# Four more products on TensorE ahead of each wait for the marks of a quad of edges

## The chip, the cores and the metric

The kernel runs on one core of one Trainium2 chip. The metric is the device time of one execution in microseconds (us), as the median of several runs. The engines are PE (TensorE: matmuls), DVE (VectorE), ACT (ScalarE), POOL (GpSimd) and SP (SyncE, which here issues DMAs). Each works through its own list of instructions in order, and they wait for each other by semaphores.

## The reference: what is computed

Four graph layers in a row over 1250 nodes with 1024 features and 20000 edges, sorted by destination. In each, `h = relu(layernorm(x))`, and the layer's result is added to `x`.

```
L0: W = zeros(1024,1024).at[src, dst].add(edge_weight);  x + h @ W.T + bias
L1: two layers  h @ W_self + mean_of_neighbours(h) @ W_neigh + b
L2: relu(segment_sum((h @ W)[src] * norm, dst) + b), with self loops
L3: eight relations: sum over r of mean_r(h) @ weight[r], + h @ root + bias; then a gate
```

For L0 the edge weights of equal (src, dst) pairs have to be summed into one entry of a 1024 x 1024 table, for L1 and L2 the edges of equal pairs have to be counted into a 1280 x 1280 table of adjacency counts.

## The kernel before, in words

**The loop over quads (the change is here).** The edges lie as columns of 128; four columns are a quad, and there are 40 quads (`QUADS`). A scatter that adds must not meet the same address twice in one step, so equal edges of a quad are found and summed first. Each edge has a key that is unique for its (src, dst) pair. For each quad:

- ACT `spread` (L847) makes `diag`: four 128 x 128 identities scaled by the keys of the four columns.
- PE `cast` (L1044) multiplies all ones with `diag`: an f32 product of 512 columns, shown as two matmul records, which puts the 512 keys in every partition. ACT `copy_row` (L856) copies that to `key_row`.
- DVE `mark` (L1339) compares `key_row` with the keys of its own four columns (four instructions at L1345, into `same`) and makes `before`, the equal edges that come earlier (L1349). It then raises `same_ready`.
- PE `sum_equal` (L1051) waits for `same_ready` and makes 20 small products: 16 of `same` with 5 columns of `values` and 4 of `before` with one column. `values` holds ones and the edge's weight in three bf16 parts.
- DVE `take_sums` (L1351) reads the sums, writes the summed weight, the count and the two table indices (`idx`) of the quad's edges.

PE's order in the loop (L1197 to L1205) is cast of quad q + 1, then sums of quad q. DVE's order is marks of q + 1, then take of q. `cast`, `diag`, `key_row`, `same` and the sums have two buffers each. The first cast stands ahead of the loop, and the last two calls of `sum_equal` behind it.

**What is beside the loop.** POOL scatters each quad into the weight table as soon as its indices are there (`scatter`, L779): first 33 quads into `wtab`, then all 40 into the adjacency table `atab`, then the last 7 into `wtab` (`wsum_tail`), four indirect DMAs a quad; then 157 steps into `edge_tab` (L802). SP loads `x`, clears the tables at the pace of POOL's scatters (L581), then loads rows of `wtab` (L606) once the quads that touch them have landed.

**What comes after the loop.** DVE makes edge codes and the moments of `x`; ACT normalises; PE transposes h (`turn`) and multiplies it with the weight table in four passes over its rows (`edge_group`, `PASSES`). Products are done with a high and a low part of h and of the weights: three fp32r matmuls of 512 columns per piece. Then come the groups of L1 (`wide_group`: 24 matmuls each) and, once `self0` and `neigh0` are done, the sums by destination: ten destination tiles of two halves, 20 products each (`sum_counts`, L1171), for which SP loads the two adjacency tables' tile (`counts_raw` at L627, `land` at L630; `land` has one buffer) and DVE adds them (`counts`, L1528). L2 and L3 follow in the same way.

All matmuls are recorded under the helper's line L1042, so they are told apart by their tiles.

Of the kernel before, what the change touches and what calls it, by code (L numbers as in the profile page):

```python
# [172 lines left out]
COUNTS_AT = [(5, 7), (2, 6), (2, 6)]  # L173
ADD_COUNTS_AT = [(8, 9), (5, 8), (5, 8)]
LAST_ROWS = EDGE_COLS - P


def weights_at(group):
# [8 lines left out]
def build(nc, x, src, dst, etype, eweight, b0, self0, neigh0, b10, self1, neigh1, b11, gcn, b2, rel,  # L187
# [23 lines left out]
    with ctx:  # L211
# [15 lines left out]
        def sem(name):  # L227
            return ctx.enter_context(nc.semaphore(name))
# [36 lines left out]
        def prep(name, shape, dt):  # L265
            size = 2 if dt == BF16 else 4
            for d in shape[1:]:
                size *= d
            t = place(name, shape, dt, at[0])
            at[0] += -(-size // 32) * 32  # L270
            return t
# [40 lines left out]
        values = prep("values", [P, EDGE_COLS * 2 * COLS], BF16)  # L312
# [10 lines left out]
        ones_b = prep("ones_b", [P, P], BF16)  # L323
# [73 lines left out]
        banks = [ctx.enter_context(nc.psum_tensor(f"bank{i}", [P, 512], FP32)) for i in range(8)]  # L397
# [7 lines left out]
        consts = sem("consts")  # L405
# [4 lines left out]
        keys_ready = sem("keys_ready")  # L410
# [120 lines left out]
        def taken(use):  # L531

            if use in ACC_NO:
                return acc_done, ACC_NO[use]
            group = use[1]
            (name, _, half), n = BLOCKS[group // TILES], group % TILES
            if name in Y_OF:
                return (y1_lo if half else y_copied), TILES * Y_OF[name] + n + 1
            if name == "root":
                return acc_step, ADD_NO["root", group]  # L540
            if name == "gate_u":
                return z_taken, group - GATE_U + 1
            return evicted, staged(group) + 1
# [27 lines left out]
        def _(sp):  # L571
# [122 lines left out]
            for group in range(EDGE_GROUPS, GATE_U + 1):  # L694
                q, n = divmod(group, TILES)
                name, _, half = BLOCKS[q]
                if group in SUMS_AT:
                    sums(SUMS_AT[group])
# [61 lines left out]
        def _(pool):  # L760
            pool.memset(rows_i[0:LAST_ROWS, 1, :, :], 2000).then_inc(consts, 1)
            pool.memset(rows_f[0:LAST_ROWS, 1, 3, :], 0.0).then_inc(consts, 1)
            pool.memset(zeros[:, :], 0.0).then_inc(consts, 1)
# [76 lines left out]
        def _(act):  # L840
# [62 lines left out]
            def take(group):  # L903
                (name, _, half), n = BLOCKS[group // TILES], group % TILES
                r, bank = ROWS[n], bank_of("group", group)
                if name in ("rel", "gate_x"):
                    i = staged(group)
                    act.wait_ge(group_done, done_no(group))
                    if i >= STAGE_SLOTS:
                        act.wait_ge(stage_stored[i % STAGE_SLOTS], 16 * (i // STAGE_SLOTS))  # L910
                    if i == 0:
                        act.wait_ge(tail_done, TILES)
                    nc.scalar.activation(stage[0:r, i % STAGE_SLOTS, :], bank[0:r, :], ACT.Copy).then_inc(evicted, 1)  # L913
                if name not in Y_OF:
                    return
                a = Y_OF[name]
                act.wait_ge(group_done, done_no(group))
                if half == 0:
                    if a == 0:
                        act.wait_ge(acc_done, ACC_NO["group", first_group("neigh0") - 1])  # L920
                        act.wait_ge(edges_placed, 1)
                    if a == 1:
                        act.wait_ge(acc_done, ACC_NO["group", group - TILES])
                    if a == 2:
                        act.wait_ge(y0_lo, TILES + n + 1)
                    nc.scalar.activation(y_raw[0:r, n, :], bank[0:r, :], ACT.Copy).then_inc(y_copied, 1)
                    return
                nc.scalar.activation(strip(hT_hi, 0, n), as_strip(bank[0:r, :]), ACT.Copy).then_inc(y1_hi, 1)
                act.wait_ge(y_copied, TILES * a + n + 1)
                nc.scalar.activation(strip(hT_lo, 0, n), as_strip(y_raw[0:r, n, :]), ACT.Copy).then_inc(y0_hi, 1)  # L930
# [109 lines left out]
        def _(pe):  # L1040
            def mm(o, l, r, start, stop, **kw):
                return nc.tensor.matmul(o, l, r, start=start, stop=stop, **kw)  # L1042

            def cast(q, b):  # L1044

                pe.wait_ge(diag_ready, q + 1)
                if not isinstance(q, int) or q:
                    pe.wait_ge(row_ready, q)
                mm(cast_bank[b][:, :], ones_f[:, :], diag[:, b, :, :].rearrange("p j c -> p (j c)"), True, True).then_inc(cast_done, 1)

            def sum_equal(q, b):  # L1051

                pe.wait_ge(same_ready, q + 3)
                if not isinstance(q, int) or q:
                    pe.wait_ge(idx_ready, q + 1)
                for c in range(4):
                    sums = stat_bank[b][:, COLS * c:COLS * c + COLS]
                    for j in range(4):
                        last = mm(sums, same[:, b, P * (4 * j + c):P * (4 * j + c + 1)],
                                  values[:, bass.ds(COLS * (2 * (4 * q + j) + (1 if j < c else 0)), COLS)], j == 0, j == 3)  # L1060
                        if j == 0:
                            mm(sums[:, 0:1], before[:, b, c, :], values[:, bass.ds(COLS * (2 * (4 * q + c) + 1), 1)], False, False)
                last.then_inc(stat_done, 1)

            def turn_edges():

                for i, (bank, at_col, rows) in enumerate(((edges_bank, 0, 0), (edges_bank, EDGE_COLS, 1), (types_bank, 0, 2), (edge_w_bank, 0, 3))):
                    if i == 0:
                        pe.wait_ge(rows_ready, 1)
                        pe.wait_ge(consts, 5)  # L1070
                    if i == 3:
                        pe.wait_ge(edges_in, 16 * 12)
                    mm(bank[:, at_col:at_col + P], rows_f[:, 0, rows, :], ident_f[:, :], True, True, is_transpose=True)
                    last = mm(bank[:, at_col + P:at_col + EDGE_COLS], rows_f[0:LAST_ROWS, 1, rows, :],
                              ident_f[0:LAST_ROWS, 0:LAST_ROWS], True, True, is_transpose=True)
                    if i > 0:
                        last.then_inc(edges_turned, 1)
# [117 lines left out]
                mm(bank[:, :], one_hot[:, i % SPLIT_SLOTS, :], split[:, i % SPLIT_SLOTS, 1, :], False, second == 1).then_inc(summed, 1)  # L1195

            turn_edges()  # L1197
            cast(0, 0)
            with pe.Fori(0, QUADS // 2 - 1) as i:
                for b in range(2):  # L1200
                    cast(2 * i + b + 1, 1 - b)
                    sum_equal(2 * i + b, b)
            cast(QUADS - 1, 1)
            sum_equal(QUADS - 2, 0)
            sum_equal(QUADS - 1, 1)  # L1205
            count_quads()
            for f in range(KF):
# [39 lines left out]
        def _(dve):  # L1247
# [20 lines left out]
            V.tensor_copy(rows_f[:, 0, 0:3, :], rows_i[:, 0, :, :])  # L1268
            V.tensor_copy(rows_f[0:LAST_ROWS, 1, 0:3, :], rows_i[0:LAST_ROWS, 1, :, :]).then_inc(rows_ready, 1)
            dve.wait_ge(consts, 6)  # L1270
# [495 lines left out]
```

## Time and profile before

| | |
|---|---|
| Median of 3 runs | 2701.66 us (2697.03 to 2708.05) |
| The profiled execution | 2702.76 us |
| its span, first to last instruction | 2701.0 us |
| PE busy | 2541.9 us, 94% |
| DVE, ACT, POOL busy | 47%, 29%, 50% |
| Mean granted TensorE clock | 0.946 of full speed |
| Chain that ended last | PE 85%, DVE 7%, DMA 5% |

The page of the profile divides the span into 40 slices of 67.5 us; a digit is a busy share in tenths, and in the line PEclk the clock that TensorE was granted, in tenths of its full 2.4 GHz. TensorE has two levels here, 1.0 and 0.5 of that. The chain of waits follows the work that ended last back through what released each step. The timeline lists instructions in order of time, equal neighbours merged. A matmul's recorded time contains a tail that overlaps the next one, so pitches are taken from start to start.

### The profile page before, as it was taken

How to read it: one execution, taken by the hardware profiler on the slowest of the kernel's cores; microseconds unless marked ns; L12 is line 12 of the kernel's file. 1: busy time of each engine (PE TensorE's matmuls, PEld its weight loads, DVE VectorE, ACT ScalarE, POOL GpSimd, SP SyncE). 2: the span in 40 equal slices, each digit the busy share in tenths (PEclk: the TensorE clock that was granted, in tenths of full speed). 3: DMA queues.
4: the chain of work that ended last, by engine and by line, in shares of the span. 5: the costliest groups of instructions: out<-in, count | busy, mean ns of one | idle time of the engine just before them, and what ended most of it. 6: DMA issues, size and time to landing. Idle time of an engine off the chain costs nothing.

```text
span 2701.0 us, 32317 instructions
## 1 busy us (share of the span) xinstructions
PE 2541.9 (94%) x11598; PEld 1996.9 (74%) x11598; DVE 1265.8 (47%) x2433; ACT 782.4 (29%) x1372; POOL 1360.8 (50%) x1078
## 2 busy tenths in 40 slices
PE   6859799996999999999999999999999999999798
PEld 3337587784788787887788888877878788777586
DVE  6776767331331254255100110245444456777775
ACT  4542131120211213212211211333333334445442
POOL 5888788886777000000577500243444425666576
PEclk6559899998999999999999999999999999999799
DMA  6663533348421252263422322455555545566743
GB/s 199 165 123 35 97 52 58 62 82 101 74 57 32 79 172 83 78 222 131 152 79 85 103 81 77 143 158 164 160 158 163 160 147 165 171 195 207 185 131 121
DMA packets 186516, 331.52 MB, mean 123 GB/s; under 512 B 73144, under 2 KB 74024, under 8 KB 186374
## 3 DMA queue, kind: packets, MB, share of 16 engines
q1 hardware_dynamic: 102038, 236.92, 27.9%
q0 software_dynamic: 84160, 92.68, 17.9%
q8 instruction: 86, 1.41, 0.2%
q14 instruction: 56, 0.46, 0.1%
q10 hardware_dynamic: 176, 0.06, 0.0%
HBM read 241.10 MB, written 88.44 MB: 122 GB/s over the span
## 4 chain that ended last, share of the span: by engine, by line
PE 85%; DVE 7%; DMA 5%; issue 1%; ACT 1%; POOL 0%; DVEq 0%; ACTq 0%; SPq 0%; POOLq 0%
PE bank L1042 85%; DMA land<-atab 3%; DVE wide L1472 1%; DVE same L1345 1%; DVE partial L1446 1%; DVE split L1619 1%; DMA raw<-in_L_gnn_weight 1%; DVE acc L1603 1%; DMA raw<-in_L_gnn_W_neigh 0%; DVE acc L1516 0%; DVE counts L1528 0%; ACT key_row L861 0%; ACT wide L901 0%; DVE hT_lo L1463 0%; DVE before L1349 0%
## 5 line engine op out<-in xcount | busy, mean ns | idle before, releaser
L1042 PE MATMUL bank<-wide,hT_hi 128*128 128x512 f32 (+1 forms) x5440 | 1712.4, 396 | 44.1 <-DVE wide L1472 37.8
L1042 PEld LDWEIGHTS bank<-wide,hT_hi 128*128 128x128 f32 (+1 forms) x5440 | 1006.9, 187 | 284.8 <-DVE wide L1472 28.9
L1042 PE MATMUL bank<-wide,hT_lo 128*128 128x512 f32 (+1 forms) x2720 | 1069.3, 393 | 0.0
L823 POOL DMA_INDIRECT msg<-ytab,row_r x352 | 404.4, 1149 | 619.7 <-DVE split L1619 374.0
L1042 PEld LDWEIGHTS bank<-wide,hT_lo 128*128 128x128 f32 (+1 forms) x2720 | 508.8, 187 | 119.9
L1472 DVE TENSOR_TENSOR wide<-raw,wide 128x512 fp32r<-128x512 f32 x272 | 186.5, 703 | 517.8 <-ACT wide L901 517.7
L913 ACT ACTIVATE stage<-bank 128x512 f32<-128x512 f32 (+1 forms) x180 | 107.7, 598 | 676.6 <-PE bank L1042 669.0
L957 ACT ACTIVATE split<-msg,inv_r 128x512 fp32r<-128x512 f32 x352 | 247.5, 719 | 167.3 <-PE bank L1042 143.2
L788 POOL DMA_INDIRECT atab<-cnt_a,idx x157 | 265.1, 1689 | 55.2 <-issue 55.2
L1603 DVE TENSOR_TENSOR acc<-bank,acc 128x512 f32 x176 | 121.7, 691 | 321.0 <-PE bank L1042 320.1
L1619 DVE SCALAR_TENSOR_TENSOR split<-msg,inv_r,split 128x512 fp32r<-128x512 f32 x352 | 262.2, 745 | 12.0 <-ACT split L957 12.0
L788 POOL DMA_INDIRECT wtab<-wsum,idx x132 | 218.2, 1653 | 61.7 <-issue 38.4
L1042 PE MATMUL bank<-split,one_hot 128*128 128x512 f32 x704 | 231.7, 414 | 13.0 <-DVE split L1619 13.0
L901 ACT ACTIVATE wide<-raw 128x512 fp32r<-128x512 f32 x272 | 164.0, 622 | 250.0 <-DMA raw<-in_L_gnn_W_neigh 109.9
L812 POOL DMA_INDIRECT inv_r<-inv_tab,inv_at x176 | 174.0, 988 | 95.6 <-issue 56.1
L807 POOL IOTA iota_ri<- 128x128 int32 x1 | 0.2, 233 | 381.5 <-DVE acc L1550 381.5
L802 POOL DMA_INDIRECT edge_tab<-edge_code,edge_pos x157 | 161.2, 1027 | 50.6 <-issue 50.6
L1042 PE MATMUL bank<-hT_lo,counts 128*128 128x512 f32 (+1 forms) x600 | 148.6, 403 | 33.0 <-DVE counts L1528 31.7
L1042 PEld LDWEIGHTS bank<-split,one_hot 128*128 128x128 f32 x704 | 134.6, 195 | 53.2 <-DVE split L1619 19.9
L1042 PEld LDWEIGHTS bank<-hT_lo,counts 128*128 128x128 f32 (+1 forms) x600 | 114.5, 192 | 63.7 <-issue 36.6
L1042 PE MATMUL bank<-hT_hi,counts 128*128 128x512 f32 (+1 forms) x600 | 142.8, 392 | 0.0
L1463 DVE TENSOR_TENSOR hT_lo<-bank,hT_hi 128x512 fp32r<-128x512 f32 (+2 forms) x144 | 81.6, 589 | 119.5 <-ACT hT_hi L893 119.5
(192 smaller groups left out, 1642.6 us busy)
## 6 DMA issues: line engine op xcount, KB each, us to landing
ytab<-stage SPq DMA_DIRECT2D x144, 256.0 KB, 2.8
raw<-in_L_gnn_weight SPq DMA_DIRECT2D x128, 256.0 KB, 5.2
counts_raw<-atab SPq DMA_DIRECT2D x30, 640.0 KB, 4.7
land<-atab SPq DMA_DIRECT2D x30, 640.0 KB, 6.3
x<-acc SPq DMA_DIRECT2D x27, 512.0 KB, 5.0
atab<-zeros SPq DMA_DIRECT2D x20, 640.0 KB, 4.4
wtab<-zeros SPq DMA_DIRECT2D x2, 4096.0 KB, 17.7
raw<-wtab SPq DMA_DIRECT2D x32, 256.0 KB, 4.6
```

What stands on the lines that cost most here:

```text
L788: pool.indirect_dma_start(out=tabs[j], out_offset=bass.IndirectOffsetOnAxis(ap=idx[:, m, t:t + 1], axis=0), in_=val[:, t - first_col:t - f ...
L802: pool.indirect_dma_start(out=edge_tab, out_offset=bass.IndirectOffsetOnAxis(ap=edge_pos[:, t:t + 1], axis=0), in_=edge_code[:, t:t + 1], ...
L812: pool.indirect_dma_start(out=inv_r[:, t:t + 1], out_offset=None, in_=inv_tab, in_offset=bass.IndirectOffsetOnAxis(ap=inv_at[:, t:t + 1], ...
L823: pool.indirect_dma_start(out=msg[:, i % MSG_SLOTS, :], out_offset=None, in_=ytab[half], in_offset=bass.IndirectOffsetOnAxis(ap=row_r[:, t ...
L901: nc.scalar.activation(wide_of(j, 0), raw_of(j), ACT.Copy).then_inc(wide_hi, 1)
L913: nc.scalar.activation(stage[0:r, i % STAGE_SLOTS, :], bank[0:r, :], ACT.Copy).then_inc(evicted, 1)
L957: nc.scalar.activation(split[:, i % SPLIT_SLOTS, 0, :], msg[:, i % MSG_SLOTS, :], ACT.Copy, scale=inv_r[:, t:t + 1]).then_inc(split_hi, 1)
L1042: return nc.tensor.matmul(o, l, r, start=start, stop=stop, **kw)
L1463: V.tensor_tensor(hT_lo[:, f, cols], turn_bank[unit % 3][:, 0:WIDTH[c]], hT_hi[:, f, cols].bitcast(FP32), ALU.subtract).then_inc(turned_lo, 1)
L1472: V.tensor_tensor(wide_of(j, 1), raw_of(j), wide_of(j, 0).bitcast(FP32), ALU.subtract).then_inc(wide_lo, 1)
L1603: V.tensor_tensor(into, banks[6 + pair % 2][:, :], into, ALU.add).then_inc(acc_step, 1)
L1619: V.scalar_tensor_tensor(out=split[:, at_slot, 1, :], in0=msg[:, i % MSG_SLOTS, :], scalar=inv_r[:, t:t + 1], in1=split[:, at_slot, 0, :]. ...
```

## The change

`FILL` is 4. Ahead of each wait of `sum_equal` for the marks, PE makes four bf16 products of an all-ones 128 x 128 (`ones_b`) with the first 512 columns of `values`, into bank 2, which nothing reads before it is written again. Since these read `ones_b` and `values`, PE waits for both (`consts` 10, `keys_ready` 1) once, ahead of the first cast; bank 2 held the turned edge weights, which DVE has read before it raises `keys_ready`. No semaphore is raised by the new products. There are 40 calls, so 160 products.

```diff
+FILL = 4
...
+            def keep_busy():
+
+                for _ in range(FILL):
+                    mm(banks[2][:, :], ones_b[:, :], values[:, 0:512], True, True)
+
             def sum_equal(q, b):
 
+                keep_busy()
                 pe.wait_ge(same_ready, q + 3)
...
             turn_edges()
+            pe.wait_ge(consts, 10)
+            pe.wait_ge(keys_ready, 1)
             cast(0, 0)
             with pe.Fori(0, QUADS // 2 - 1) as i:
```

## Rows read from the trace of the kernel before

**Rows 1.** The page, its 40 slices: granted TensorE clock in tenths.

```profile
PEclk6559899998999999999999999999999999999799
```

**Rows 2.** Chain of waits, 86 to 123 us: start us, us, what.

```profile
94.73 1.27 PE bank L1042 x20
...
100.72 1.28 PE bank L1042 x20
...
107.70 1.28 PE bank L1042 x20
...
111.41 0.61 ACT key_row L861
...
114.01 0.44 DVE before L1349
...
114.60 1.28 PE bank L1042 x20
```

**Rows 3.** Busy time by stretch; after POOL come PEclk, DMA share, GB/s.

```profile
20.00:156.00 136.00, 111.42 (x876) 53.17 (x876) 101.76 (x361) 66.14 (x185) 108.78 (x65) 0.53 0.64 153
89.50:93.90 4.40, 4.40 (x24) 1.68 (x24) 2.60 (x10) 1.76 (x5) 3.79 (x3) 0.50 0.39 45
93.90:97.30 3.40, 2.30 (x23) 1.23 (x22) 3.21 (x13) 1.76 (x5) 2.79 (x3) 1.00 1.04 329
326.00:329.40 3.40, 2.01 (x9) 1.32 (x8) 3.30 (x10) 0.73 (x3) 2.92 (x2) 1.00 0.93 255
```

**Rows 4.** Timeline, PE: start us, us, what [idle before].

```profile
96.34 1.12 PE L1042 MATMUL bank<-diag,ones_f 128*128 128x512 f32 x2 [0.34 <-issue]
...
109.30 2.07 PE L1042 MATMUL bank<-diag,ones_f 128*128 128x512 f32 x2 [0.32 <-issue]
111.17 0.21 PE L1042 MATMUL bank<-values,same 128*128 x1
...
111.75 2.05 PE L1042 MATMUL bank<-diag,ones_f 128*128 128x512 f32 x2
...
158.89 1.49 PE L1042 MATMUL bank<-in_tile,ones_b 128*128 128x400 bf16 x4 [3.20 <-DVE quad_no L1318]
```

**Rows 5.** Timeline, 0 to 60 us: the start of the loop.

```profile
14.75 3.78 PE L1042 MATMUL bank<-diag,ones_f 128*128 128x512 f32 x4 [1.03 <-ACT diag L853]
...
19.12 0.97 DVE L1307 COPY values<-w_parts 128x480 bf16<-128x480 bf16 x2
...
20.12 1.67 DVE L1345 TENSOR_SCALAR same<-key_row,key 128x512 bf16<-128x512 f32 x4
```

**Rows 6.** Timeline: the loop's last indices, POOL's scatter, the table's last rows.

```profile
155.96 0.15 DVE L1360 TENSOR_TENSOR idx<-idx_f,spare 128x8 int32<-128x8 f32 x1
...
278.74 1.55 POOL L788 DMA_INDIRECT wtab<-wsum,idx  x1 [0.30 <-issue]
...
293.97 2.43 SPq L606 DMA_DIRECT2D raw<-wtab  x4
...
314.02 0.67 DVE L1468 TENSOR_TENSOR raw<-raw 128x512 f32<-128x512 f32 x1
```

**Rows 7.** Sums by destination: tile `counts`, page's DMA issues, chain, POOL's timeline.

```profile
L1042 PE MATMUL bank<-hT_lo,counts x200: 387/393/768, 580.3 to 705.0; 128*128 128x512 f32 x81, 98*128 98x512 f32 x9, 128*98 128x512 f32 x9, 98*98 98x512 f32 x1
L1042 PE MATMUL bank<-hT_hi,counts x200: 387/391/400, 584.9 to 709.6; 128*128 128x512 f32 x81, 98*128 98x512 f32 x9, 128*98 128x512 f32 x9, 98*98 98x512 f32 x1
...
land<-atab SPq DMA_DIRECT2D x30, 640.0 KB, 6.3
...
608.54 19.69 DMA land<-atab
...
660.29 17.68 DMA land<-atab
...
606.42 2.28 POOL L788 DMA_INDIRECT wtab<-wsum_tail,idx  x1 [0.30 <-issue]
...
669.40 0.99 POOL L802 DMA_INDIRECT edge_tab<-edge_code,edge_pos  x1 [0.30 <-issue]
```

## The prediction

> **What bounds the kernel now.** I read the page's slices first: the granted TensorE clock is near full over most of the span, and the low digits stand in the first three slices (to 200 us), at 608 to 675 us and near the end [rows 1]. The loop that the change touches lies in those first slices. Then I read the chain of waits in that loop. Per pair of quads it is one cast on PE (2.07 us [rows 4]), the copy of the key row on ACT (0.61), the marks on DVE until `before` is written (111.41 + 0.61 to 114.45, with the start of the marks 2.4 us), and the sums on PE (1.28) after 0.15 us of waiting. Two pairs take 100.72 to 107.70 and 107.70 to 114.60, so 6.98 and 6.90 us, 3.47 us a quad [rows 2]. No engine is full: from 20 to 156 us PE is busy 111.4 of 136 us, DVE 101.8; the clock averages 0.53, so at most 6% of the loop ran at 2.4 GHz [rows 3].
>
> The same loop also shows what the clock is worth. From 89.5 to 93.9 us PE happened to be busy without a gap; then the granted clock rose to 1.00, PE was busy 2.30 of 3.40 us, and it fell back [rows 3]. In that spell a cast took 1.12 us, where it takes 2.07 at 1.2 GHz [rows 4], and the pair 94.73 to 100.72 took 5.99 us: 3.00 us a quad [rows 2].
>
> **The change, part by part.**
>
> *The products.* There are 4 in each of 40 calls, 160 products of 128 weight columns and 512 moving columns. They go to bank 2, which is free after `keys_ready`. The nearest row is the count of quads: 4 products of the same weights with 400 columns, 1.49 us at 1.2 GHz [rows 4], 0.37 each. For 512 columns I take 0.48, so 1.9 us a quad at 1.2 GHz, and half, 0.95, at 2.4, since the cast halved too. They stand after the cast of the next quad and ahead of the wait for the marks. Behind them in PE's order are the sums of this quad, and then the cast after next; DVE's take of the sums, ACT's next key row and so the next marks wait for those. POOL and SP issue nothing more.
>
> *PE's share at each clock.* Queued sums take 0.58 us (111.17 to 111.75), a cast keeps PE 1.87 us (109.30 to 111.17) at 1.2 GHz [rows 4] and 0.92 at 2.4 by its 1.12 us less the same 0.20. Sums that PE waited for take 1.61 with the loop's turn (94.73 to 96.34 [rows 2, 4]). At 2.4 GHz a pair costs PE 2 x 0.92 + 2 x 0.95 + 0.58 + 1.61 = 5.93 us, just under the 5.99 of the spell: the marks cover the products, and the chain keeps its length. At 1.2 GHz it costs 2 x 1.87 + 2 x 1.9 + 0.58 + 0.91 (sums queued, 0.33 for the turn) = 9.0 us, 4.5 a quad, and PE has no gap.
>
> *The clock.* That gapless state is what stood ahead of the rise at 93.9. So I expect the rise after the first quads, and I charge two quads at 4.5. Whether it holds has rows on both sides: 326.0 to 329.4, with PE busy 2.01 of 3.40 us, kept 1.00; 93.9 to 97.3, busy 2.30, lost it [rows 3]. The difference is in kind: the loop's busy time is mostly short sums of 5 or 1 columns, in the later stretch it is products of 512. The change adds 0.95 us of long products to each quad's 0.92 of cast, 1.87 us in 3.0, which is nearer to the stretch that kept it. The Trainium skill ("TensorE: Matmul & The Clock Gate", the section "Why this matters for your kernels") warns of long idle gaps between bursts of matmuls as what loses the clock. By that alone the present loop, whose pair has gaps of 0.3 (108.98 to 109.30) and 0.8 us (113.80 to 114.60) [rows 2, 4], ought to run at 2.4 GHz already, and the products would bring nothing but their own time; the 0.53 of the loop disagrees.
>
> *The moved waits.* PE now waits for `keys_ready` before the first cast, which ran at 14.75. DVE's last copy into `values` ends at 20.09, and the first marks began at 20.12 [rows 5]. Now the cast (2.10 to its reader), the key row (0.61) and 0.2 of start come after 20.09, so the first marks start near 23.0: 2.9 us late. The wait for `consts` is met by then and costs nothing.
>
> *The loop's sum.* It now runs from 20.12 to the last `idx` at 156.11, 136.0 us [rows 5, 6], 3.40 a quad. After: 2.9 + 2 x 4.5 + 38 x 3.0 = 125.9, a lead of 10 us. The bounds: if only DVE's busy time bound the quads (101.76 / 40 = 2.54), 108.4, a lead of 27; if the clock never rose, 2.9 + 40 x 4.5 = 182.9, 47 us lost. I take the spell's 3.0, which is this very loop.
>
> *What the lead meets next.* POOL's scatter into the edge table has its own pace; it has issued 129 of its 132 steps at 280.3, while SP loads the last rows of that table at 293.97 and DVE uses them at 314.02 [rows 6]. These loads wait for slots that PE frees, so a lead of 10, and up to some 13, passes. The next fixed place is the sums by destination, from 580.3: each half takes 4.6 us of products, a tile 9.2, yet the ten tiles take until 710 [rows 7]. The chain there is the `land` loads, 19.69 and 17.68 us each where the median is 6.3 [rows 7]. The slow loads coincide with POOL's tail scatter, which starts at 606.42 and has given way to the next scatter at 669.40 [rows 7], set by POOL and not by PE. A PE that is 10 us early finishes 1.1 tiles more before 606: each remaining one took (710 - 606.4) / 7.2 = 14.4 us. So 10 to 16 us come out; I take 12, since after 669 the pitch is short again. From there to the end PE is near full, and its waits are its own.
>
> **Sum.** 2702.76 - 12 = 2690.8 for the profiled execution, which stood 1.1 us above the median of the runs, so 2690 against 2701.7. What can be told from no change is 0.5%, 13.5 us, so below 2688.2 or above 2715.2: the forecast lies close to the lower bound.
>
> **The rivals.**
>
> *The sums by destination take the lead back.* SP's ten loads of `y_raw` come just ahead of the slow stretch and move with PE; if these, rather than POOL's scatter, make the `land` loads slow, or if the last adjacency steps (until 606) hold the last tile, the lead shrinks to 0 to 6: 2699. For it: the first slow load is the longest. Against it: the load at 660.29, 54 us later, is as slow.
>
> *The clock does not hold (slower).* Each time it falls, PE is the bound, at 4.5 us a quad, until it rises again. The loop is even where 2.9 + 40 x (4.5 - 1.5 w) = 136, w = 0.78: with less than 78% of the quads at 2.4 GHz it becomes slower. At half, 2.9 + 40 x 3.75 = 152.9: 17 us lost, 2719; never, 2749. For it: the spells of before each fell back. Against it: a quad then held half as many long products as now.
>
> *The lead grows.* If the marks of successive quads follow without waiting (2.75 a quad, between the spell's 3.0 and DVE's 2.54), the lead is 19.6 by the same sum, two tiles escape the slow stretch, and some 20 us come out: 2681.
>
> **How the numbers follow.** Forecast 0.50 (2690, alone 2684 to 2696), lead taken back 0.20, clock not holding 0.12, lead grows 0.18. Faster by over 0.5%: the whole of the last and 0.22 of the forecast's own spread, 0.40. Slower: most of the clock's failure, 0.10. Within 0.5%: 0.50. The range reaches from 2678, just under the grown lead, to 2704, just over the lead taken back; it leaves out the clock's failure and the tails of the others, under 2 in 10.
>
> **What would show it.** Right: a granted clock near 1.00 from about 30 us to the loop's end, casts of 1.1 us, pairs of 6.0 us, the first marks at 23, the last `idx` near 146, the first sums by destination near 570, the tail scatter still at about 606. Wrong: a clock that alternates in the loop, PE without a gap at 4.5 us a quad, or the first sums by destination at 570 and the last still at 710.

## The result, and the profile after

The changed kernel took 2669.45 us (median of 6 runs, 2665.64 to 2676.57) beside 2694.18 for the kernel before (6 runs, 2687.95 to 2708.05): ratio 0.9903, 95% interval 0.9879 to 0.9927. On another chip, later, it was 2662.64 beside 2687.80: 0.9914, 0.9888 to 0.9939. So the change is worth some 23 to 26 us, about 1%. The forecast of 2690, with 2678 to 2704 around it, was too high, and so was its lower end.

The page's clock line and then the busy time by stretch, the loop's, in the changed kernel (profiled execution 2668.86 us, span 2667.1), to be set beside [rows 1, 3]. In the second, after POOL come PEclk, DMA share and GB/s:

```profile
PEclk9969899998999999999999999999999999999799
```

```profile
20.00:142.00 122.00, 113.09 (x1039) 58.79 (x1040) 100.33 (x365) 69.24 (x193) 93.73 (x57) 1.00 0.65 149
```

The first two digits went from 6 and 5 to 9 and 9, and the loop, 136 us at a granted clock of 0.53, is now 122 us at 1.00. PE's busy time in it, 113.1 us, is hardly more than the 111.4 of before: the products were paid for by casts that take half as long. The start of the loop on PE, and one pair of quads from its middle (timeline; start us, us, what, idle before it):

```profile
20.72 3.75 PE L1046 MATMUL bank<-diag,ones_f 128*128 128x512 f32 x4 [6.47 <-DVE values L1319]
...
24.27 1.72 PE L1046 MATMUL bank<-values,ones_b 128*128 128x512 bf16 x4
...
27.00 1.10 PE L1046 MATMUL bank<-diag,ones_f 128*128 128x512 f32 x2
...
100.92 1.12 PE L1046 MATMUL bank<-diag,ones_f 128*128 128x512 f32 x2 [0.36 <-issue]
101.88 1.03 PE L1046 MATMUL bank<-values,ones_b 128*128 128x512 bf16 x4
102.75 0.17 PE L1046 MATMUL bank<-values,same 128*128 x1
...
103.25 1.11 PE L1046 MATMUL bank<-diag,ones_f 128*128 128x512 f32 x2
104.20 1.03 PE L1046 MATMUL bank<-values,ones_b 128*128 128x512 bf16 x4
105.21 0.18 PE L1046 MATMUL bank<-values,same 128*128 x1
...
106.82 1.12 PE L1046 MATMUL bank<-diag,ones_f 128*128 128x512 f32 x2 [0.34 <-issue]
```

Only the first two casts (3.75 us) and the first four products (1.72) run at the lower of the two levels. From 27 us on a cast takes 1.1 us, four products 0.87 from their start to the next (101.88 to 102.75), and a pair 5.90 (100.92 to 106.82). In the second half of the pair the sums start at 105.21, 0.16 us after DVE has finished `before`, the products having ended as well (104.20 + 0.87): the two just fit side by side. DVE's timeline, from the first marks to the last indices of the loop, for [rows 5, 6]:

```profile
23.54 1.67 DVE L1357 TENSOR_SCALAR same<-key_row,key 128x512 bf16<-128x512 f32 x4 [2.92 <-ACT key_row L865]
...
104.62 0.43 DVE L1361 TENSOR_TENSOR before<-same,below 128x512 bf16<-128x512 bf16 x1
...
141.26 0.15 DVE L1372 TENSOR_TENSOR idx<-idx_f,spare 128x8 int32<-128x8 f32 x1
```

The first marks are 3.4 us later than before and the last indices 14.7 us earlier. The sums by destination, for [rows 7]: tile `counts` from 545 to 735 us, then the chain of waits there, then POOL's timeline:

```profile
L1046 PE MATMUL bank<-hT_lo,counts x200: 387/392/768, 564.0 to 678.7; 128*128 128x512 f32 x81, 98*128 98x512 f32 x9, 128*98 128x512 f32 x9, 98*98 98x512 f32 x1
L1046 PE MATMUL bank<-hT_hi,counts x200: 387/390/400, 568.6 to 683.3; 128*128 128x512 f32 x81, 98*128 98x512 f32 x9, 128*98 128x512 f32 x9, 98*98 98x512 f32 x1
```

```profile
604.95 7.96 DMA atab<-cnt_a,idx
...
613.16 16.43 DMA land<-atab
...
643.65 17.70 DMA land<-atab
```

```profile
606.80 1.55 POOL L792 DMA_INDIRECT wtab<-wsum_tail,idx  x1 [0.30 <-issue]
```

The stage starts 16.3 us earlier (580.3 to 564.0) and ends 26.3 earlier (709.6 to 683.3). POOL's scatter of the last quads starts where it did (606.42, now 606.80), and two slow loads are left on the chain, where the one of before had four (10.39 and 16.83 us beside the two of [rows 7]).

Ahead of these loads the chain has a new course. SP waits for the adjacency steps of a tile before it loads it, and the load at 613.16 is put down to POOL's last steps, which landed at 612.9 (604.95, 7.96 us); from there back to the loop the chain runs through POOL's scatters. On the page POOL has 16% of the chain that ended last, where it had 0%. PE had gone on to its next tile at 612.55, so this wait cost 0.3 us at most; but a PE that is earlier still would meet it there.

### The profile page after: what moved, and what is told of

The parts are those of the page before. It is cut to its first block, busy times and chain, and to the rows that moved or that the text cites. A ratio compares the mean times of both kernels' runs of the same rounds, so it can differ in the third digit from the quotient of the medians.

```text
span 2667.1 us, 32637 instructions
## 1 busy us (share of the span) xinstructions
PE 2533.7 (95%) x11757; PEld 1998.2 (75%) x11758; DVE 1263.2 (47%) x2433; ACT 781.9 (29%) x1372; POOL 1354.4 (51%) x1078
## 4 chain that ended last, share of the span: by engine, by line
PE 70%; POOL 16%; issue 5%; DMA 5%; DVE 3%; ACT 0%; DVEq 0%; ACTq 0%; SPq 0%; POOLq 0%
PE bank L1046 70%; POOL atab L792 9%; POOL wtab L792 7%; DMA land<-atab 2%; DMA raw<-in_L_gnn_weight 1%; DMA wtab<-wsum,idx 1%; DMA atab<-cnt_a,idx 1%; DVE split L1631 1%; DVE wide L1484 1%; DVE acc L1615 1%; DMA raw<-in_L_gnn_W_self 0%; DMA rows_f<-in_edge_weight 0%; DVE counts L1540 0%; DVE one_hot L1629 0%; POOL acc L839 0%
```

## The experiments

Theory 1: the products hold the clock, and that alone makes the loop shorter. Theory 2: the lead grows in the sums by destination, because the slow loads there are made by POOL's scatter of the last seven quads, which starts at a time of its own. The table collects the places that decide from every kernel's profile, one execution each (us): the first marks and last indices from DVE's timeline, the sums by destination from the tile `counts`.

| kernel | first marks | last indices | first and last of the sums by destination | span |
|---|---|---|---|---|
| before | 20.1 | 156.0 | 580.3, 709.6 | 2701.0 |
| before, second profile | 20.7 | 156.3 | 580.9, 703.4 | 2684.2 |
| changed | 23.5 | 141.3 | 564.0, 683.3 | 2667.1 |
| changed, second profile | 23.6 | 141.3 | 564.1, 680.6 | 2660.3 |
| waits only, no products | 23.7 | 159.8 | 583.8, 709.2 | 2688.6 |
| 2 products | 23.6 | 148.9 | 571.0, 692.1 | 2671.1 |
| 8 products | 22.9 | 153.2 | 577.5, 693.2 | 2674.4 |
| 30 short products | 22.9 | 177.6 | 599.9, 731.9 | 2713.4 |
| waits behind the first cast | 20.7 | 142.5 | 568.6, 688.7 | 2669.0 |
| lead given back | 23.5 | 143.5 | 583.4, 705.8 | 2683.5 |
| changed, no scatter of the last quads | 22.9 | 141.9 | 564.9, 660.3 | 2640.9 |
| before, no scatter of the last quads | 20.7 | 156.9 | 581.7, 685.1 | 2664.6 |
| before, `y_raw` loads late | 20.7 | 156.3 | 580.8, 704.1 | 2682.2 |
| changed, that scatter late | 23.5 | 142.1 | 566.7, 662.2 | 2652.6 |

**The waits alone**

```diff
-FILL = 4
+FILL = 0
```

> No product is made (FILL 0); only the two waits ahead of the first cast are left of the change. Theory 1 (the products hold the clock, and that alone shortens the loop): the granted clock of the loop is near 0.53 again, a quad takes 3.4 us, the first marks start at 23.5 us and the last indices are written at about 159, 3 us later than before; the time is that of before plus 0 to 5 us, ratio 1.000 to 1.002. Rival (the later start puts the engines' orders into another step, and that is where the lead comes from): the last indices come at 141 to 150 and the ratio is near 0.993.

Ratio 1.0013 (0.9995 to 1.0031), last indices at 159.8. Theory 1 stands, its rival falls: without products the clock of the loop is 0.56 (20 to 160 us), and against the second profile of before the loop ends 3.4 us later, as its first marks start 3.0 us later.

**Two and eight products** (`FILL = 2`, `FILL = 8`)

> Two products ahead of each wait instead of four. If two hold the clock for the whole loop: 1.00 granted, pairs of 5.9 us as with four (the marks are the chain, the products lie beside them), last indices at 141. If they hold it for a part: the clock alternates, cold pairs cost 6.9 us or a little more, and the last indices come between 141 and 160. If the number of products did not matter because the marks' chain is bound elsewhere, the clock would be at 1.00 and still nothing would change against four.

> Eight products ahead of each wait. The clock stays at 1.00. By the trace of the changed kernel, four products take 0.86 us from start to start, a cast 0.95, queued sums 0.51, the loop's turn about 0.33, so PE needs 2 x (0.95 + 1.72 + 0.51) + 0.33 = 6.7 us a pair and is the bound, against 5.9 with four: 20 pairs give the last indices at 157, the lead of the loop is gone and the time is that of before within 10 us. Rival (the marks' chain is longer than PE's work even so, there is slack left): pairs stay under 6.2 us and the last indices under 148.

Busy time from 30 to 150 us with 2 products, the same with 8, and the timeline of the casts of a pair with 8:

```profile
30.00:150.00 120.00, 102.38 (x927) 53.01 (x923) 97.74 (x350) 64.91 (x181) 99.94 (x61) 0.90 0.62 147
```

```profile
30.00:150.00 120.00, 119.89 (x1108) 62.53 (x1105) 93.72 (x333) 63.55 (x179) 99.93 (x61) 1.00 0.62 147
```

```profile
102.02 1.12 PE L1046 MATMUL bank<-diag,ones_f 128*128 128x512 f32 x2
...
105.21 1.10 PE L1046 MATMUL bank<-diag,ones_f 128*128 128x512 f32 x2
...
108.51 1.12 PE L1046 MATMUL bank<-diag,ones_f 128*128 128x512 f32 x2
```

With two the clock is lost now and then (0.90), the last indices come 7.6 us later than with four, and the one run took 2672.89 us. With eight it holds, PE has no gap left (119.89 of 120 us), and a pair costs 6.49 us (102.02 to 108.51) where four products leave it at 5.90. Four lie beside the marks; four more do not. The last indices came at 153.2 where 157 was worked out from 6.7 a pair, and the one run took 2676.14, 10.5 us under the median of before beside it: just more than the expectation allowed, with a lead of only 3.1 us at the loop's end.

**Thirty short products**

```diff
-FILL = 4
+FILL = 30
...
-                    mm(banks[2][:, :], ones_b[:, :], values[:, 0:512], True, True)
+                    mm(banks[2][:, 0:COLS], ones_b[:, :], values[:, 0:COLS], True, True)
```

> Instead of four products of 512 columns, 30 products of 5 columns ahead of each wait, by the sums' 0.029 us each about the same time on PE (0.87 us). Theory (what the prediction argued: the difference between the stretches that kept the clock and those that lost it is one of kind, long products against short): the clock falls back as in the loop before, granted 0.5 to 0.7 on average, and the last indices come at 152 to 165. Rival (time without a gap on PE is what counts, whatever fills it): granted clock 1.00 to the end of the loop and last indices at 141 to 145.

Busy time of the whole loop, and the timeline of one call with the cast before it:

```profile
20.00:178.00 158.00, 149.61 (x2080) 94.36 (x2080) 105.43 (x362) 69.27 (x193) 124.61 (x76) 0.52 0.56 132
```

```profile
100.58 2.07 PE L1046 MATMUL bank<-diag,ones_f 128*128 128x512 f32 x2 [0.32 <-ACT diag L857]
102.45 0.99 PE L1046 MATMUL bank<-values,ones_b 128*128 128x5 bf16 x30
```

PE is busy 95% of the loop (149.61 of 158), more than with the four long products (93%), the thirty take the same time on it, and the granted clock is 0.52. The loop ends 21.3 us later than in the second profile of before, beyond the 152 to 165 us that were expected, and the run took 2715.13. This is what the prediction's slower rival described: products that do not hold the clock, and PE as the bound.

**The waits behind the first cast**

```diff
+            cast(0, 0)
             pe.wait_ge(consts, 10)
             pe.wait_ge(keys_ready, 1)
-            cast(0, 0)
```

> The changed kernel with its two waits behind the first cast, which reads neither the ones in bf16 nor the values. Theory (the waits ahead of the first cast cost what the first marks lost, 3.4 us): the first marks start at 20.1 us again, the last indices come at 138, and the time is 3 us under that of the changed kernel, ratio to before near 0.989. Rival (what lies behind the loop meets a fixed time, so 3 us more of lead are lost): the indices come at 138 and the ratio is that of the changed kernel, 0.990.

The first marks came back to 20.7, but the last indices came at 142.5, and the ratio is 0.9927 (0.9890 to 0.9964). DVE's timeline has the reason in time, if not in cause; in this kernel every second set of marks is slower:

```profile
103.12 1.90 DVE L1357 TENSOR_SCALAR same<-key_row,key 128x512 bf16<-128x512 f32 x4 [0.77 <-ACT key_row L865]
...
105.97 1.67 DVE L1357 TENSOR_SCALAR same<-key_row,key 128x512 bf16<-128x512 f32 x4
...
109.24 1.90 DVE L1357 TENSOR_SCALAR same<-key_row,key 128x512 bf16<-128x512 f32 x4 [0.77 <-ACT key_row L865]
```

In the changed kernel both take 1.67, so the pair is 6.12 us here (103.12 to 109.24) against 5.90: twenty pairs lose more than the start gives. What slows these marks was not settled; neither the theory nor the rival had it.

**The lead given back**

```diff
             edge_codes()
+            for j in range(30):
+                link(V.tensor_scalar(same[:, 0, 0:4 * P], key_row[:, 0, :], key[:, j:j + 1], None, ALU.is_equal))
```

(the added lines stand ahead of `edge_codes()`, in DVE's list)

> The changed kernel with 30 compares of 512 elements on DVE, one after the other, between the loop and the edge codes, some 15 us; their results are read by nothing. All that DVE and PE do behind the loop starts that much later, the loop's indices do not. Theory (the whole gain is the lead that PE has behind the loop, 14.7 us, and what it grows to): from the moments of x on, every time is that of before within 2 us, the sums by destination end at about 710, and the time is that of before, ratio 0.998 to 1.002. Rival (part of the gain is elsewhere, such as POOL's or SP's earlier indices): the ratio stays under 0.996.

Ratio 1.0028 (1.0015 to 1.0041). DVE's timeline in this kernel, then in the second profile of before and in the changed kernel:

```profile
143.62 18.09 DVE L1654 TENSOR_SCALAR same<-key_row,key 128x512 bf16<-128x512 f32 x30
...
167.73 0.21 DVE L1460 BATCH_NORM_AGGREGATE moments<-partial 128x2 f32<-128x12 f32 x1
```

```profile
161.93 0.21 DVE L1448 BATCH_NORM_AGGREGATE moments<-partial 128x2 f32<-128x12 f32 x1
```

```profile
147.15 0.21 DVE L1460 BATCH_NORM_AGGREGATE moments<-partial 128x2 f32<-128x12 f32 x1
```

The compares took 18.09 us, more than the 15 meant, so the first moments of `x` came at 167.7 where before had them at 161.9 and the changed kernel at 147.2: 5.8 us later than before. Taking back 20.5 us took all of the gain and some 7 us more (2692.97 beside 2686.09; the profiled execution, 2685.24, is the shortest of the ten). So the gain is the lead that DVE and PE have behind the loop and what it grows to, and the loop's earlier indices as such bring nothing that shows here.

**Without the scatter of the last quads**, in the changed kernel and in the one before

```diff
-            for q in TAIL_QUADS:
-                scatter("w", q, wsum_tail, TAIL_COL)
```

> The changed kernel without POOL's scatter of the last seven quads into the weight table, so those quads' weights are left out of it. Theory 2 (the slow loads in the sums by destination are made by that scatter, whose start at 606 us is POOL's): the loads of the adjacency tiles at 613 and 643 us, which took 16.4 and 17.7 us, take some 6, the sums by destination end near 565 + 10 x 9.2 = 657 instead of 684, and the time is 15 to 27 us under that of the changed kernel, ratio to before 0.980 to 0.985. Rival (the slow loads are made by SP's own loads of y_raw that move with PE, or by the scatter into the edge table, which now starts at once): the loads stay above 12 us and the end of the sums stays near 680.

> The kernel before without the same scatter (the last seven quads' weights are left out). Theory 2: the slow stretch is gone here too, the ten tiles take some 9.2 us each from 580 and end at about 675, and the time is 25 to 40 us under that of before, more than the same cut brings to the changed kernel, since before lost more there; the distance between this kernel and the changed one with the same cut is the loop's lead alone, 14 to 18 us. Rival (the gain beyond the loop has nothing to do with the scatter): the distance stays at 25 us or more.

Changed 2643.85, ratio to before 0.9850 (0.9828 to 0.9871); before 2665.05, 0.9926 (0.9904 to 0.9947). What waited for the adjacency loads (tile `land`, 570 to 735 us; PE's waits for the added tile, in us and how many, and the loads), in the second profile of before, then in the two kernels without the scatter, before and changed:

```profile
  PE bank L1042: 22.4, 5
...
DMA to landing us min/median/max: 4.7/11.1/16.6
```

```profile
  PE bank L1040: 8.1, 3
...
DMA to landing us min/median/max: 4.9/7.2/13.4
```

```profile
  PE bank L1044: 3.1, 3
...
DMA to landing us min/median/max: 5.0/7.2/8.6
```

The busy time from 606 to 670 us, in the second profile of before and then in the same kernel without the scatter, ends with the DMA share and GB/s:

```profile
606.00:670.00 64.00, 44.25 (x172) 34.76 (x170) 13.42 (x16) 5.27 (x6) 41.26 (x28) 0.84 0.93 116
```

```profile
606.00:670.00 64.00, 55.79 (x230) 44.35 (x229) 18.66 (x20) 7.40 (x8) 49.68 (x48) 0.92 0.63 146
```

The first half of theory 2 is shown: with this scatter gone, POOL goes on to the edge table at 605.6, with 48 steps in this stretch where there were 28, and yet the DMA engines are busy 63% instead of 93% and move more. The longest load takes 13.4 and 8.6 us where it took 16.6; PE's waits fall from 22.4 to 8.1 us in the kernel before, and from 22.3 and 19.4 (its two profiles) to 3.1 in the changed one. The scatter costs the kernel before 21 us (2686.1 to 2665.1), less than the 25 to 40 that were expected. The second half falls. The two kernels without it should have stood 14 to 18 us apart, and they stand 21.2 apart, between the expectation and its rival's 25. The busy time of this stage in the two (before, then changed) shows how:

```profile
581.70:685.10 103.40, 95.19 (x400) 75.63 (x399) 29.54 (x33) 11.67 (x14) 81.76 (x72) 0.95 0.59 145
```

```profile
564.90:660.30 95.40, 92.26 (x401) 73.66 (x400) 29.44 (x33) 11.67 (x14) 77.27 (x60) 1.00 0.60 155
```

The stage is 8.0 us shorter in the changed kernel even so: PE waits 5.0 us less for the counts (8.1 to 3.1), and needs 2.9 us less for the same products (95.19 to 92.26), its clock being 1.00 where the longer waits left 0.95. An earlier PE meets fewer late loads here, whatever makes them late. What made the load of 13.4 us late in the kernel before, with the scatter gone, was not tested; the ten `y_raw` loads were issued there from 601.2 to 606.3, just ahead of it.

**The loads of `y_raw` late**, in the kernel before

```diff
-                    if a == 0 and d == 3:
+                    if a == 0 and d == TILES:
                         sp.wait_ge(y0_lo, TILES)
```

> The kernel before, with SP's ten loads of y_raw moved from behind the fourth destination tile's load to behind the last one. Theory 2 (the scatter of the last seven quads makes the adjacency loads slow): the loads between 606 and 670 us still take 11 to 20 us, PE waits some 22 us for the counts (22.4 and 31.0 in the two profiles of before), and the time is that of before within 0.2%. Rival (the prediction's, these ten loads make the adjacency loads behind them slow): the first of them, at 608, falls to some 8 us, PE's wait to 12 to 20, and the time by 5 to 10 us, ratio 0.996 to 0.998.

Ratio 0.9987 (0.9969 to 1.0006). The chain of waits there, after the ten loads were moved, and PE's waits for the added tile:

```profile
608.96 15.89 DMA land<-atab
...
626.47 10.29 DMA land<-atab
...
638.38 17.49 DMA land<-atab
...
668.84 13.70 DMA land<-atab
```

```profile
  PE bank L1042: 26.3, 4
```

The load at 608.96 is as slow as in the second profile of before (16.55 at 609.10), and PE waits 26.3 us, between the 22.4 and 31.0 of the two profiles of before, where the rival had 12 to 20. So the prediction's rival of the `y_raw` loads falls for the kernel with the scatter. (The time alone would not tell: the rival's 0.998 lies inside the interval.)

**The kernel before and the changed one again**

> The kernel before, unchanged, for a second profiled execution. Theory (the stall on the loads of the third layer pair's weights at 881 to 900 us, which the profile of before has and that of the changed kernel does not, is an accident of single executions): it is absent or shorter here, and the time is some 7 us under that of the first profile. Rival (it belongs to the kernel): it is there again, with its loads of some 12 us.

> The changed kernel itself, beside the kernel before on another chip. Theory (about 1.15 us of time for each us that the loop gains: giving back 20.5 us of lead cost 23.5 us between the medians): a gain of 16 to 20 us, ratio 0.9925 to 0.994, so the first comparison's 25 us was 5 to 8 too high for the kernels themselves. Rival (the change is worth 25 us wherever it runs): ratio 0.990 to 0.991.

The second profile of before is 16.8 us shorter than the first, where some 7 were expected. In the first, the chain of waits has a load of weights of 11.97 us, and the clock is low behind it; in the second, and in both of the changed kernel, PE runs through (first, then second profile of before):

```profile
881.28 11.97 DMA raw<-in_L_gnn_W_neigh
```

```profile
825.76 144.45 PE bank L1042 x633
```

The sums by destination are the other large part: they last 129.3 us in the first and 122.5 in the second. So the 33.9 us by which the first two spans differ are not the kernels' alone: the second two differ by 23.9 (2684.2 to 2660.3). The changed kernel's second comparison, 0.9914, agrees with the first. The 16 to 20 us that I had worked out from the lead given back were too few, though its interval reaches to 0.9939.

**The scatter of the last quads late**

```diff
-            for q in TAIL_QUADS:
-                scatter("w", q, wsum_tail, TAIL_COL)
...
+            for q in TAIL_QUADS:
+                scatter("w", q, wsum_tail, TAIL_COL)
+            for i in range(TABLES):
+                pool.wait_ge(added["w"][i], landed(i, QUADS))
```

(from ahead of the scatter into the edge table to behind it)

> The changed kernel with POOL's scatter of the last seven quads into the weight table moved behind the one into the edge table, and POOL's wait for it before its next work. It is meant for these inputs, where those quads hold no edge of the weight table. Theory 2 (that scatter makes the adjacency loads slow, and its results are in no hurry): the sums by destination run as without it and end near 661 us, POOL's later work is in time, and the time is near that of the kernel without the scatter: ratio to before 0.984 to 0.987. Rival (the scatter is as dear in its new place, where weights are loaded for the groups that follow): the end of the sums moves to 661 and the time stays within 8 us of the changed kernel's.

2654.14, ratio to before 0.9874 (0.9851 to 0.9897), 8.5 us under the changed kernel beside it (2662.64): a version that beats both, for inputs in which the last seven quads hold no edge of the weight table. The sums by destination end at 662.2. In its new place the scatter begins at 817.36. The chain there, then PE's timeline where that load has landed:

```profile
833.16 14.66 DMA raw<-in_L_gnn_W_neigh
```

```profile
849.25 1.22 PE L1049 MATMUL bank<-wide,hT_hi 128*128 128x512 f32 x2 [5.19 <-DVE wide L1487]
```

The load of weights took 14.66 us to land. PE had work for a part of that time and stood still three times, for 8.0 us in all (the last one 5.19), and two products then took 1.22 us where they had taken 0.62. The waits and the slower products come near the 10 us that are missing to the 2643.85 without the scatter (another set of runs). In the second profile of the changed kernel no load of weights from 780 to 900 us took more than 6.2. That the scatter slows this load is inferred from where it stands; no run shows it apart. The ratio lies just outside both expectations, between them.

## Why the prediction was wrong

**The clock: right.** It rose after the first quad and held to the end of the loop, with casts of 1.1 us and four products at 0.87 (0.95 was taken), and without products nothing of it happened. The reason given was that the calls bring products of 512 columns where the loop had mostly short ones. The run with thirty short products bears it out as far as these two fillings go: 0.52 at 95% busy against 1.00 at 93%. The Trainium skill ("TensorE: Matmul & The Clock Gate", the section "Why this matters for your kernels") puts the loss of clock down to long idle gaps; PE in that run had gaps of 0.3 to 0.4 us and stayed at the lower level, so here the trace is against reading the rule as enough by itself.

**The moved waits: nearly right.** The first marks were put at 23.0 and came at 23.5, because the first cast starts at 20.72, where 20.09 was counted on. In the second profile of before the marks themselves begin at 20.7, and against that one the delay is the 2.9 us of the forecast.

**The loop's sum: the step that failed.** "2.9 + 2 x 4.5 + 38 x 3.0 = 125.9, a lead of 10 us" measured 3.4 + 117.9 = 121.3, a lead of 14.7. Two terms were too dear. No quad cost 4.5: the first four products ran slowly, but the marks behind them still followed 2.1, 3.2 and 3.2 us apart, and against the average of 2.95 a quad (117.9 / 40) the two quads are 3.1 of the 4.6 us between the two sums. The others cost 2.95 and not the 3.00 of one pair read in a loop at the lower clock, 38 times: some 2 us. The 0.5 of the waits goes the other way. The mechanism was right.

**What the lead meets next: the other step.** "From 10 to 16 us come out; I take 12" took too little. The lead passed the weight table whole (the prediction calls `wtab` the edge table there) and reached the sums by destination as 16.3 us. The prediction's own rule, 14.4 us for each tile of 9.2 that escapes the stretch behind 606, gives 16.3 / 9.2 x 14.4 = 25.5, and the first pair of profiles shows 26.3 at the end of the stage. With the second profiles a tile behind 606 takes (703.8 - 606.5) / 7.2 = 13.5 us, the rule gives 16.8 / 9.2 x 13.5 = 24.7, and the stage starts 16.8 us and ends 22.8 us earlier. So the growth is 6 to 10 us, and the rule's 25.5 and 24.7 come near the 26.3 and 22.8 that were measured. That is in part luck, since the table does not bear the rule out as a price for each us: against the second profile of before, the stage starts 3.4 us earlier with eight products and ends 10.2 earlier, and with two products it starts 9.9 earlier and ends only 11.3 earlier (one execution each). That the slow loads are made by POOL's scatter and not by SP's `y_raw` was right, by the runs without the scatter and the one with `y_raw` late; that the growth hangs on that scatter alone was not, as it grew by 8 us without it.

**The base.** The sum was made against 2702.76. The medians of before in five sets of runs lay between 2686.1 and 2694.2. Of the 20.5 us from 2690 down to 2669.45, 7.5 are this base (2701.66 to 2694.18), and 13 are the gain: 12 was forecast and about 25 came.

**The rivals.** "The lead grows" came nearest, and not by its mechanism: the quads did not fall to 2.75, the pairs stayed at 5.90, and nearly two tiles escaped all the same, as 16.3 us of lead are 1.8 tiles of 9.2. Of "take the lead back", the adjacency steps did come to hold a tile, for 0.3 us at most. "The clock does not hold" was seen with other products, and cost 21 us at the end of the loop.

## What to carry to other kernels

Where a loop of short dependent steps runs at the lower clock, work that nothing reads can pay for itself, if it fits beside the wait: try several amounts, since two products lost the clock at times and eight made PE the bound. A lead made early is worth what the next stage with a time of its own makes of it, so work out how many of that stage's tiles escape, expect steps and not a price for each us, and take the base and the stage's time from more than one execution. Look also at who shares the memory with that stage: moving one scatter was worth another 8.5 us.

## What I had not expected of the hardware

- The loop with PE 95% busy by short products was granted 0.52, the one with PE 93% busy by four long ones a quad 1.00.
- In the first microseconds the granted clock of the profile cannot be read by itself: it gives 1.00 from 20 to 22 us of the changed kernel, where two casts took 3.75 us and those at 1.00 later take 1.1 each. The durations tell the level.
- Two scatters of POOL differ in what they do to other loads: in the kernel before, behind 606 us, PE waited 22.4 us (and 31.0) for the adjacency loads beside the one that adds into the weight table, and 8.1 beside the one that writes the edge table, though that one issued 48 steps from 606 to 670 us where the other stretch had 28.
- The same four compares on DVE take 1.67 or 1.90 us, steadily, in loops that differ only in how their engines stand to each other.
